# An image mixer restructured into a three-stage pipeline whose rounds are interleaved with a sort

### Which function is being tuned?

```python
x = x + conv_block(_ln_c(x))          # 64 images of 128 channels x 32x32: the "mixer"
t = _to_tokens(x)                     # 64*1024 tokens of 128
t = t + ffn(_ln_t(t), ..., edge_index)
return _from_tokens(t, x)

def _ln_c(v, eps=1e-6):               # LayerNorm over the channels; _ln_t the same with eps=1e-5
    return (v - mean(v, axis=1)) / sqrt(var(v, axis=1) + eps)
def conv_block(x):
    out1 = conv3x3(binact(x + b11), binweight(w1))       # binact: sign; binweight: sign * mean|w|
    out1 = bn(out1, g1m, be1m, m1m, v1m) + x + b12
    out1 = where(out1 > 0, out1, a1 * out1) + b13
    out2 = conv1x1(binact(out1 + b21), binweight(w2))
    out2 = bn(out2, g2m, be2m, m2m, v2m) + out1 + b22
    return where(out2 > 0, out2, a2 * out2) + b23
# ffn: graph attention over 524,288 edges (the edges are sorted by target here) gates 4 experts, top 2 per token
```

### Which lines change?

The mixer becomes a class whose engine programs are emitted round by round. It has three stages in place of the earlier deeper pipeline: round r centres image r, convolves image r-1 and finishes image r-2, in 66 rounds of straight-line code. LayerNorm no longer transposes: a float32 product with a centring matrix takes away the mean of the channels, ScalarE copies and squares the result, eight products with a column of 1/128 give the variances, and eight products with an identity spread the reciprocal deviations over the channels, which VectorE multiplies in. GpSimd's two additions and VectorE's `bn_stats`, `bn_aggr` and clamp go; VectorE has seven operations of 128x1024 and two short reciprocals per image. ScalarE takes the second clamp (Relu).

The sort's core becomes a generator of 429 units (a unit is half a row step, a pair of crossing chunks, or a small piece). VectorE, ScalarE and TensorE each take units of it at 8 gaps per round (`u()`), 429 units spread evenly over 66 x 8 gaps. The crossing goes through two PSUM cells of 512 columns, eight chunks, in place of one of 4096 columns in four chunks. The preparation of both runs ahead in one block; the last merge of the sort and `places` follow the mixer.

```diff
+class Mixer:
...
+        self.ROUNDS, self.GAPS = self.IMAGES + 2, 8
...
+    def vector(self, v, r, u):
+        S = self.S
+        k, j = r - 2, r - 1
+        if self.has(k):
+            v.wait_ge(S["conv2"], k + 1)
+            need(v, S["xm"], k)
+            v.scalar_tensor_tensor(out=self.z2[:, :], in0=self.conv_ps[:, :], scalar=self.scale[:, 1:2], in1=self.out1[:, :],
+                                   op0=ALU.mult, op1=ALU.add).then_inc(S["z2"], 1)
+        u()
+        if self.has(k):
+            v.wait_ge(S["z2"], k + 1)
+            v.scalar_tensor_tensor(out=self.sum2[:, :], in0=self.z2[:, :], scalar=self.last_shift, in1=self.xin[:, k % self.WIDE, :],
+                                   op0=ALU.add, op1=ALU.add).then_inc(S["sum2"], 1)
+            v.wait_ge(S["sum2"], k + 1)
+            v.wait_ge(S["neg2"], k + 1)
+            need(v, S["xc2"], k - 1)
+            need(v, S["stx%d" % (k % 2)], 16 * (k // 2))
+            v.scalar_tensor_tensor(out=self.xm[:, k % 2, :], in0=self.neg2[:, :], scalar=self.less2, in1=self.sum2[:, :],
+                                   op0=ALU.mult, op1=ALU.add).then_inc(S["xm"], 1)
+        u()
+        if self.has(j):
+            v.wait_ge(S["sd1"], j + 1)
+            need(v, S["bc1"], j)
+            v.reciprocal(self.rs1[:, :], self.sd1[:, :]).then_inc(S["r1"], 1)
+        u()
+        if self.has(j):
+            v.wait_ge(S["bc1"], j + 1)
+            v.wait_ge(S["sq1"], j + 1)
+            need(v, S["sg1"], j)
+            need(v, S["z1"], j)
+            v.tensor_tensor(self.xn[:, :], self.xc1[:, :], self.ln1_ps[:, :], ALU.mult).then_inc(S["xn"], 1)
+        if self.has(k):
+            v.wait_ge(S["sd2"], k + 1)
+            need(v, S["bc2"], k)
+            v.reciprocal(self.rs2[:, :], self.sd2[:, :]).then_inc(S["r2"], 1)
+        u()
+        if self.has(k):
+            v.wait_ge(S["bc2"], k + 1)
+            v.wait_ge(S["sq2"], k + 1)
+            need(v, S["rows"], k - 1)
+            need(v, S["stt%d" % (k % 2)], 16 * (k // 2))
+            v.tensor_tensor(self.tn[:, k % 2, :], self.xc2[:, :], self.ln2_ps[:, :], ALU.mult).then_inc(S["tn"], 1)
+        u()
+        u()
+        if self.has(j):
+            v.wait_ge(S["conv"], j + 1)
+            v.wait_ge(S["xn"], j + 1)
+            need(v, S["out1"], j)
+            v.scalar_tensor_tensor(out=self.z1[:, :], in0=self.conv_ps[:, :], scalar=self.scale[:, 0:1], in1=self.xn[:, :],
+                                   op0=ALU.mult, op1=ALU.add).then_inc(S["z1"], 1)
+        u()
+        if self.has(j):
+            v.wait_ge(S["z1"], j + 1)
+            v.wait_ge(S["neg1"], j + 1)
+            need(v, S["z2"], j)
+            need(v, S["sg2"], j)
+            v.scalar_tensor_tensor(out=self.out1[:, :], in0=self.neg1[:, :], scalar=self.less1, in1=self.z1[:, :],
+                                   op0=ALU.mult, op1=ALU.add).then_inc(S["out1"], 1)
+        u()
+    def centered(self, pe, out, x, signal):
+        for hf in range(self.HALVES):
+            last = pe.matmul(out[:, hf*512:(hf+1)*512], self.cen[:, :], x[:, hf*512:(hf+1)*512], start=True, stop=True)
+        last.then_inc(signal, 1)
+    def variance(self, pe, out, square, signal):
+        for b in range(self.BLK):
+            last = pe.matmul(out[:, b:b+1], square[:, b*P:(b+1)*P], self.share[:, :], start=True, stop=True)
+        last.then_inc(signal, 1)
+    def spread(self, pe, out, rs, signal):
+        for b in range(self.BLK):
+            last = pe.matmul(out[:, b*P:(b+1)*P], rs[:, b:b+1].broadcast_to([P, P]), self.ident[:, :], start=True, stop=True)
+        last.then_inc(signal, 1)
...
+    def tensor(self, pe, r, u):
+        S = self.S
+        k, j = r - 2, r - 1
+        u()
+        u()
+        if self.has(k):
+            pe.wait_ge(S["xm"], k + 1)
+            need(pe, S["rw"], k)
+            self.centered(pe, self.ln2_ps, self.xm[:, k % 2, :], S["xc2"])
+        u()
+        if self.has(j):
+            pe.wait_ge(S["r1"], j + 1)
+            self.spread(pe, self.ln1_ps, self.rs1, S["bc1"])
+        if self.has(k):
+            pe.wait_ge(S["sq2"], k + 1)
+            self.variance(pe, self.ln2_ps, self.sq2, S["var2"])
+        u()
+        if self.has(k):
+            pe.wait_ge(S["r2"], k + 1)
+            self.spread(pe, self.ln2_ps, self.rs2, S["bc2"])
+        u()
+        if self.has(j):
+            pe.wait_ge(S["sg1"], j + 1)
+            need(pe, S["z2"], j)
+            self.convolve(pe, j, 0)
+        u()
+        if self.has(j):
+            self.convolve(pe, j, 1).then_inc(S["conv"], 1)
+        if self.has(r):
+            pe.wait_ge(S["x%d" % (r % self.WIDE)], 16 * (r // self.WIDE + 1))
+            need(pe, S["xn"], r)
+            self.centered(pe, self.ln1_ps, self.xin[:, r % self.WIDE, :], S["xc1"])
+        if self.has(k):
+            pe.wait_ge(S["tn"], k + 1)
+            for b in range(self.BLK):
+                last = pe.matmul(self.ln2_ps[:, b*ROW:(b+1)*ROW], self.tn[:, k % 2, b*P:(b+1)*P], self.wg[:, :], start=True, stop=True)
+            last.then_inc(S["rows"], 1)
+        u()
+        u()
+        if self.has(j):
+            pe.wait_ge(S["sg2"], j + 1)
+            for hf in range(self.HALVES):
+                last = pe.matmul(self.conv_ps[:, hf*512:(hf+1)*512], self.w2T[:, :], self.sg2[:, hf*512:(hf+1)*512], start=True, stop=True)
+            last.then_inc(S["conv2"], 1)
+        if self.has(r):
+            pe.wait_ge(S["sq1"], r + 1)
+            self.variance(pe, self.ln1_ps, self.sq1, S["var1"])
+    def scalar(self, act, r, u):
+        S, BLK = self.S, self.BLK
+        k, j = r - 2, r - 1
+        if self.has(k):
+            act.wait_ge(S["z2"], k + 1)
+            need(act, S["xm"], k)
+            act.activation(self.neg2[:, :], self.z2[:, :], ACT.Relu, bias=self.relu_shift2, scale=-1.0).then_inc(S["neg2"], 1)
+        u()
+        u()
+        if self.has(k):
+            act.wait_ge(S["xc2"], k + 1)
+            need(act, S["tn"], k)
+            need(act, S["var2"], k)
+            act.activation(self.xc2[:, :], self.ln2_ps[:, :], ACT.Copy)
+            act.activation(self.sq2[:, :], self.ln2_ps[:, :], ACT.Square).then_inc(S["sq2"], 1)
+        u()
+        if self.has(k):
+            act.wait_ge(S["var2"], k + 1)
+            need(act, S["r2"], k)
+            act.activation(self.sd2[:, :], self.ln2_ps[:, 0:BLK], ACT.Sqrt, bias=self.eps[:, 1:2]).then_inc(S["sd2"], 1)
+        u()
+        if self.has(j):
+            act.wait_ge(S["xn"], j + 1)
+            need(act, S["conv"], j - 1)
+            act.activation(self.sg1[:, j % 2, 1:self.H+1, 1:self.W+1], self.xn[:, :].rearrange("p (h w) -> p h w", w=self.W),
+                           ACT.Sign, bias=self.col["b11"]).then_inc(S["sg1"], 1)
+        u()
+        u()
+        if self.has(r):
+            act.wait_ge(S["xc1"], r + 1)
+            need(act, S["xn"], r)
+            act.activation(self.xc1[:, :], self.ln1_ps[:, :], ACT.Copy)
+        if self.has(j):
+            act.wait_ge(S["z1"], j + 1)
+            need(act, S["out1"], j)
+            act.activation(self.neg1[:, :], self.z1[:, :], ACT.Relu, bias=self.relu_shift1, scale=-1.0).then_inc(S["neg1"], 1)
+        u()
+        if self.has(r):
+            need(act, S["var1"], r)
+            act.activation(self.sq1[:, :], self.ln1_ps[:, :], ACT.Square).then_inc(S["sq1"], 1)
+        if self.has(j):
+            act.wait_ge(S["out1"], j + 1)
+            need(act, S["conv2"], j)
+            act.activation(self.sg2[:, :], self.out1[:, :], ACT.Sign, bias=self.sign_shift2).then_inc(S["sg2"], 1)
+        u()
+        if self.has(k):
+            act.wait_ge(S["rows"], k + 1)
+            need(act, S["str%d" % (k % 2)], 16 * (k // 2))
+            table = self.ln2_ps[:, 0:BLK*ROW].rearrange("p (b r) -> p b r", r=ROW)
+            act.activation(self.tables["agg"][:, k*BLK:(k+1)*BLK, :], table[:, :, 0:16], ACT.Identity)
+            act.activation(self.rw[:, k % 2, :, :], table, ACT.Identity).then_inc(S["rw"], 1)
+        if self.has(r):
+            act.wait_ge(S["var1"], r + 1)
+            need(act, S["r1"], r)
+            act.activation(self.sd1[:, :], self.ln1_ps[:, 0:BLK], ACT.Sqrt, bias=self.eps[:, 0:1]).then_inc(S["sd1"], 1)
+class Pace:
+    def __init__(self, parts, units, gaps):
+        self.parts, self.units, self.gaps, self.passed, self.given = parts, units, gaps, 0, 0
+    def __call__(self):
+        self.passed += 1
+        while self.given < self.passed * self.units // self.gaps:
+            next(self.parts, None)
+            self.given += 1
...
+def sort_keys(nc, edges_d, keys_d, half, flag, mix):
...
+        UNITS = COL_BITS * (COL_BITS + 1) + PART_BITS * (1 + 2 * (PAIRS + 1) + PART_BITS - 1 + 2 * (COL_BITS - 1))
...
             def cross(a, b):
 
                 x = len(crossing_source)
                 crossing_source.append(a)
+                settle()
                 v.sem_inc(to_turn, 1)
-                for c in range(TURN_CHUNKS):
```

(253 more changed lines are left out.)

562 lines of the change are left out of this document (211 added, 351 removed).

### What did one profiled run look like?

How to read it: one execution, slowest core, us unless ns; L and a number is a source line. 1 busy time by engine, 2 the same in 40 slices (tenths; PEclk the granted TensorE clock), 3 DMA queues, 4 the chain that set the end, 5 groups by cost and what they waited for, 6 DMA issues and landing times. The chain is left out here.

```text
span 10851.5 us, 49926 instructions
## 1 busy us (share of the span) xinstructions
PE 3930.1 (36%) x10085; PEld 1688.9 (16%) x10147; DVE 3839.7 (35%) x7442; ACT 1997.6 (18%) x3788; POOL 4870.7 (45%) x4842
## 2 busy tenths in 40 slices
PE   0011088843333333333333433333333343332033
PEld 0011055621111111111111111111111111110000
DVE  9999888833211111112111111211211111121278
ACT  0000077721111111111111111111111111111011
POOL 0000055554545545554554554555455455455652
PEclk9755588866666666666666666666666666665555
DMA  0000033311111111111111111111111111111146
GB/s 16 0 0 1 31 109 122 121 50 27 28 27 39 29 28 39 28 28 38 28 28 27 39 28 28 39 29 28 38 28 29 27 39 28 28 36 26 36 159 203
DMA packets 333987, 464.52 MB, mean 43 GB/s; under 512 B 158255, under 2 KB 233986, under 8 KB 317058
## 3 DMA queue, kind: packets, MB, share of 16 engines
q1 hardware_dynamic: 186282, 406.11, 10.8%
q0 software_dynamic: 147552, 56.95, 4.8%
HBM read 232.79 MB, written 229.93 MB: 43 GB/s over the span
## 5 line engine op out<-in xcount | busy, mean ns | idle before, releaser
L868 POOL DMA_INDIRECT e_got<-rows,e_index x4352 | 4110.5, 945 | 3809.5 <-DVEq L965 2502.6
L1397 ACT ACTIVATE ex_hh<-ex_hid_ps,ex_b 128x512 f32<-128x512 f32 x1024 | 695.8, 686 | 5948.8 <-remote 3868.8
L1368 PE MATMUL ex_kept_ps<-ex_hh,ex_w 128*128 128x512 f32 x1024 | 792.5, 867 | 2556.1 <-ACT ex_kept L1389 1195.0
L938 DVE TENSOR_TENSOR e_adv<-e_got,e_near 128x256 f32<-128x256 f32 x68 | 53.7, 789 | 4190.5 <-ACT e_near L893 4002.8
L1363 PE MATMUL ex_out_ps<-ex_hs,ex_w 128*128 128x512 f32 x1024 | 768.1, 841 | 1147.7 <-DVE ex_hs L1416 753.4
L1416 DVE TENSOR_TENSOR ex_hs<-ex_hh,ex_gate_ps 128x512 f32<-128x512 f32 x512 | 345.9, 686 | 1744.0 <-issue 825.6
L1317 PE MATMUL ex_hid_ps<-ex_lower,ex_w 128*128 128x512 f32 x1024 | 811.8, 889 | 0.0
L1368 PEld LDWEIGHTS ex_kept_ps<-ex_hh,ex_w 128*128 128x128 f32 x1024 | 231.7, 259 | 3023.9 <-ACT ex_hh L1397 1727.7
L1317 PE MATMUL ex_hid_ps<-ex_tn,ex_w 128*128 128x512 f32 x1024 | 578.8, 650 | 0.0
L710 POOL MEMSET q_word<- 128x128 int16 x1 | 0.2, 204 | 1076.4 <-POOLq L89 1076.4
L1358 PE MATMUL ex_out_ps<-ex_turned,ex_b 36*128 36x512 bf16 x64 | 38.5, 601 | 1066.3 <-DVE ex_o L1410 1066.3
(11 more groups left out here) (381 smaller groups left out, 6026.0 us busy)
## 6 DMA issues: line engine op xcount, KB each, us to landing
e_got<-rows,e_index POOLq DMA_INDIRECT x4352
kept<-ex_kept SPq DMA_DIRECT2D x64, 1024.0 KB
c_kept<-kept SPq DMA_DIRECT2D x64, 1024.0 KB
sums<-e_out SPq DMA_DIRECT2D x68, 768.0 KB
m_xin<-in_x_dram SPq DMA_DIRECT2D x64, 512.0 KB, 4.3
mid<-m_xm SPq DMA_DIRECT2D x64, 512.0 KB, 2.9
norm<-m_tn SPq DMA_DIRECT2D x64, 512.0 KB, 4.5
ex_tn<-norm SPq DMA_DIRECT2D x64, 256.0 KB
```

Source lines behind the costliest of these rows:

```text
L868: pool.indirect_dma_start(got[:, at % 2, c, :], None, rows_d, bass.IndirectOffsetOnAxis(ap=index[:, at % 2, c:c+1], axis=0)).then_inc(S["g ...
L1368: pe.matmul(self.kept_ps[:, :], self.w2[:, e, f, :], self.hh[:, s % 2, :], start=(f == 0), stop=(f == HID - 1)).then_inc(S["w2"], 1)
L1397: act.activation(self.hh[:, s % 2, :], self.hid_ps[:, s % 2, :], ACT.Gelu, bias=self.b1[:, s % self.GATED // HID, s % HID:s % HID + 1]).th ...
```

### What were the times without the change?

| | before |
|---|---|
| median of 3 runs | 10845.5 us (10836.8 to 10848.15) |
| the profiled execution's own time | 10853.18 us |
| its span | 10851.5 us |
| DVE busy in the span | 3839.7 us (35%) |
| PE busy in the span | 3930.1 us (36%) |
| POOL busy in the span | 4870.7 us (45%) |
| mean granted TensorE clock | 0.66 |

### What was predicted before the run?

VectorE was taken to bound both stretches, 1867 us together; merged, 22.6 us of work plus stall gave 27.3 us per round, 1800 us, plus 20 us setup. With the hidden weight wait, about 70 us less: 10775 us, range 10600 to 10960.

### Did it help?

New time over old: 1.012, so slower.

| | before | after |
|---|---|---|
| median of the runs | 10842.44 us (6 runs) | 10976.5 us (10959.14 to 10983.04, 6 runs) |
| ratio to before | | 1.012 (95% interval 1.0107 to 1.0133) |
| span of the profiled execution | 10851.5 us | 10988.4 us |
| DVE busy in the span | 3839.7 us | 3659.6 us |
| PE busy in the span | 3930.1 us | 4560.4 us |

The change made the kernel 1.2% slower. All of it is there by the end of the sort, the mixer and `places`: the first VectorE operation after them, which started at 2285.87 us, now starts at 2422.14 us, 136.3 us later; the spans differ by 136.9 us.

What follows compares the result with a forecast made beforehand.

Steps and rivals of the forecast that it cites:

- 27.3 us for each of the 66 rounds: Merged stretch of sort and mixer: 22.6 us of VectorE work plus 4 to 5.5 us of stall, 1800 us in all.
- VectorE's work in the merged stretch: Per round 13.2 us of the sort and some 9.4 us per image of the mixer: 22.6 us, 1490 us in all.
- Setup and smaller chunks: Setup and smaller crossing chunks of the sort: some 20 us on top of the rounds' 1800 us.
- 17.8 us of waiting for weights: Wait before the mixer's first operation, within its 947 us; claimed to hide, making the saving about 70 us.
- 4 to 5.5 us of stall per round: VectorE in the merged rounds, waiting on the three-stage chain of ScalarE and TensorE: 4 to 5.5 us added to 22.6 us.
- the walk: Following the chain after the second residual: VectorE's waits for variance, spreads, clamp and last convolution, 4 to 5.5 us per round.
- the other outcome: Merged stretch with TensorE's clock nearer 0.7 than 0.88: some 30 us per round, about 10950 us; chance of slower 0.29.
- TensorE's work: Convolution, small float32 products, centring and the sort's transposes per merged round: estimated 20 us, about 25 at the lower clock.

### Why was the prediction wrong?

The prediction was about 70 us faster, 10775 us, from 27.3 us for each of the 66 rounds in which mixer and sort now run together; the kernel came out at 10976.5 us, 1.2% slower.

**The main cause is that the new mixer is twice as slow by itself.** With no unit of the sort in its rounds it took 1823.9 us, 27.5 us a round, where the mixer before took 947 us, 13.7 us for each of 69 rounds, its wait for weights and its preparation included. The account: 1878.6 us for the sort's core and the mixer before, plus 876.9 us that the new mixer is longer, plus 20.4 us for the sort's smaller crossing chunks (952.0 against 931.6 us), minus 767.7 us, the difference between running the two one after another and interleaved, is the merged stretch's 2008.2 us. So interleaving hid 767.7 of the sort's 952.0 us and lengthened the rounds by the other 184.3 us; what it hid was less than what the mixer had lost.

**What was right.** VectorE's work in the merged stretch was put at 1490 us and is 1446.6 us. Setup and smaller chunks were put at 20 us: the chunks took 20.4 us more, and all that lies outside the stretch, up to the experts' first operation, took 6.7 us more (136.3 us in all less the stretch's 129.6 us). VectorE's waits for crossing chunks were at most 2.8 us. One term of the sum was counted twice: the mixer's 947 us begin with its 17.8 us of waiting for weights, and this wait was taken off once more at the end. The sum gives 47 us less (1820 against 1867), not about 70; this did not turn the result.

**The step that failed** is the term "4 to 5.5 us of stall per round", the time that VectorE waits for the chain. It measured 8.5 us: 561.6 us of idle VectorE over 66 rounds. The prediction walked along one image's chain and put about 2 us at the second LayerNorm's variance, less at each spread of the reciprocal deviations, 1 us at the clamp and 1 us at the last convolution. Per round VectorE waited 3.0 us for the first spread (200.6 us in all), 1.5 us for the second (96.1 us) and 1.2 us for the first convolution (78.1 us), for which the walk had no term; the variance came to 1.0 us, the clamps to 1.1 us and the last convolution to 0.2 us. In TensorE's program the first spread stands behind the second LayerNorm's centring of the image before, and that centring waits for the same image's second residual (VectorE's last sum behind its two convolutions). With that LayerNorm one round later the wait for the first spread fell to 120.2 us, so a good part of it came from this order; the walk, along one image, did not see it.

The walk took TensorE's products at the lengths that they had in the mixer before, where the clock was 0.88. The prediction named the other outcome and its price, a clock nearer 0.7, 30 us per round and 10950 us, with a chance of 0.29 for slower; the clock was 0.76, the round 30.4 us, TensorE's work 22.7 us per round (20 expected, 25 on that side), the time 10976.5 us. That the numbers meet so well is in part luck, since the clock is only part of the stall: with unread products in TensorE's waits the clock was 0.92 and VectorE still idled 6.6 us per round. The mixer's clock of before was no guide: TensorE was busy 86% of the time there and 75% in the merged stretch, and in the new mixer alone the clock was already 0.78.

**Why the round is long, as far as runs show it.** An image's chain runs through TensorE, ScalarE and VectorE one after another, and in TensorE's program an image's convolution stands behind the second LayerNorm of the image before it. The lengths of the stretch are from one profiled execution each; the ratios are of medians.
- *LayerNorm's statistics by products are on the chain.* The variances and the spreading of the reciprocal deviations are 32 small products a round. With 4 of them the stretch was 234.9 us shorter, 3.6 us per round, even with a lower clock, and the kernel's ratio to before 0.9914 in place of 1.012.
- *The half clock.* With unread products in TensorE's two waits of a round the clock rose from 0.76 to 0.92, the stretch fell by 132.7 us and the kernel to 1.0018 of before, from 1.012, which is about 110 us. So the fall of the clock is nearly as large as the whole loss of 134 us; it acts upon the long chain and is not its origin. In the trace a centring takes 1.88 us with TensorE busy before it and 3.51 us behind a wait of 2.89 us; the clock had fallen to 0.50 at the end of the wait before that one and stayed there through both. The Trainium skill, "TensorE: Matmul & The Clock Gate", section "HAM oscillation — how this bites in real kernels", describes a loop whose waits (for DMA) let the clock fall in every pass, so that each burst of products starts at half rate; this case's trace agrees, with waits for ScalarE and VectorE: 0.50 is granted behind the first wait of the round, and 0.50 rising to 1.00 behind the second.
- *Three stages.* With the second LayerNorm one round later the stretch was 80.8 us shorter; TensorE hardly waited for the second residual any more, but VectorE's order put the next image's reciprocal behind the same residual.

The three overlap and were not run together, so they are not to be added; they don't account one by one for the 13.8 us between the two mixers' rounds. Which part of that comes from the new LayerNorm and which from fewer stages stays open. Moving the sort's units to other gaps of the round made the kernel 2.6% slower than before, so no better place for them is shown.

The Trainium skill, "Perfetto Trace Analysis", section "Optimization Strategy", says that interleaving stretches with different busiest engines may improve performance. Here VectorE was busiest in the sort (880.1 of 931.6 us), and VectorE and TensorE nearly alike in the mixer (758.1 and 761.0 of 947 us); interleaving hid 767.7 us, and the kernel was slower even so.

### What carries over to other kernels?

Before interleaving two stretches, time the reshaped part by itself: here it took 27.5 us a round alone, against 13.7 us before, and 30.4 us with the sort's units in it. Where TensorE waits in every round, work out the chain at both lengths of its products (here 1.88 and 3.51 us for a centring), and take the clock from a stretch with such waits (0.78 in the new mixer alone), not from the denser loop of before (0.84 in the mixer's block). Walk the order of each engine's program as well as one image's chain, and ask of each operation what of another image stands before it: here VectorE's largest wait was for the first spread, which stands behind the preceding image's centring.

### What had not been expected of the hardware

Less work on TensorE made other work slower: with 28 of 32 small products a round gone, the granted clock fell from 0.76 to 0.69, and the same 1152 convolution products took 376.3 us in place of 285.2 us. The reverse held too: with some 1,600 products added that nobody reads, the clock rose to 0.92 and the kernel's ratio to before fell from 1.012 to 1.0018.
